# Attention with plain values and a separate output product, one of four key and query groups copied out by ScalarE, and the last sum on TensorE

## The diff under test

Wv and Wo are no longer folded. The values of a sequence are 16 heads of 64 columns; `weigh_values` multiplies them by the probabilities into two ring banks, ACT copies these out (`heads_out`), and `outputs` multiplies by Wo with all 128 rows. `map_values` does half the columns and comes before `outputs`. The last of the four key and query groups (queries) is copied out with its bias by ACT (`queries_out`, four instructions of 128x128) and no longer by DVE. In the combination three products with the identity, summed in PSUM, take the place of DVE's two additions. The remaining hunks rename semaphores, and bring Wv, Wo and the value bias into another order on the host.

```diff
 
             def keys_out(t):
-                for n in range(K4):
+                for n in range(K4 - 1):
                     dve.wait_ge(kc_s, K4 * t + n + 1)
...
             dve.wait_ge(high, 2)
-            dve.tensor_tensor(bmap[:, 1, :], maps, bmap[:, 0, :], ALU.subtract).then_inc(low, 1)
+            dve.tensor_tensor(bmap[:, 1, :], wv, bmap[:, 0, :], ALU.subtract).then_inc(low, 1)
...
+            def queries_out(t):
+                act.wait_ge(kc_s, K4 * (t + 1))
+                if early(t, 1):
+                    act.wait_ge(qld, 16)
+                else:
+                    act.wait_ge(sc_s, 2 * t)
+                for k in range(HK):
+                    head = (K4 - 1) * HK + k
+                    ins = act.activation(kp[:, head, :], ring[2][:, k, :], ACT.Identity, bias=biases[:, head:head + 1])
+                ins.then_inc(ka_s, 1)
...
                     if n == 0 and not early(t, 1):
-                        act.wait_ge(y_s, t)
+                        act.wait_ge(hc_s, t)
                     act.activation(pT[:, n * K4:(n + 1) * K4, :], ring[n][:, :, :], ACT.Copy).then_inc(pe_s, 1)
 
+            def heads_out(t):
+                act.wait_ge(hc_s, t + 1)
+                if not early(t, 1):
+                    act.wait_ge(y_s, t)
+                for n in range(2):
+                    act.activation(hv[:, n * K4:(n + 1) * K4, :], ring[n][:, :, :], ACT.Copy).then_inc(he_s, 1)
+
             def values_out(t):
-                for n in range(K4):
-                    act.wait_ge(vc_s, K4 * t + n + 1)
-                    act.activation(vp[:, n // 2, n % 2 * K4:(n % 2 + 1) * K4, :], ring[n % 3][:, :, :], ACT.Copy).then_inc(ve_s, 1)
+                for b in range(2):
+                    act.wait_ge(vc_s, 2 * t + b + 1)
+                    act.activation(vp[:, b, :, :], ring[2 * (1 - b)][:, :, :].rearrange("p k (n e) -> p (k n) e", e=DK), ACT.Copy).then_inc(ve_s, 1)
 
...
-            act.wait_ge(folded, 2)
-            act.activation(bmap[:, 0, :], maps, ACT.Copy).then_inc(high, 1)
+            act.wait_ge(vld, 16)
+            act.activation(bmap[:, 0, :], wv, ACT.Copy).then_inc(high, 1)
...
+                if not last:
+                    queries_out(t + 1)
+                if not first:
+                    heads_out(t - 1)
                 values_out(t)
...
-            pe.wait_ge(vld, 16)
-            for j in range(HP):
-                for r in range(2):
-                    n = r * HP + j
-                    mm = pe.matmul(maps[:, n * P:(n + 1) * P], wv[rows(r), j, :], wo[rows(r), j, :], start=True, stop=True)
             mm.then_inc(folded, 1)
...
-                        pe.wait_ge(ke_s, K4 * t + 1)
+                        pe.wait_ge(ke_s, (K4 - 1) * t + 1)
...
-            def map_values(t, u, last):
-                for n in range(K4):
-                    if n == 3:
-                        pe.wait_ge(ve_s, K4 * t + 1)
-                    elif not last:
-                        pe.wait_ge(ke_s, K4 * (t + 1) + 2 + n)
-                    b, cols = n // 2, slice(n % 2 * BANK, (n % 2 + 1) * BANK)
+            def map_values(t, u, first, last):
+                for b in range(2):
+                    if b == 0 and not last:
+                        pe.wait_ge(ka_s, t + 2)
+                    if b == 1:
+                        if first:
+                            pe.wait_ge(ke_s, (K4 - 1) * (t + 2))
+                        else:
+                            pe.wait_ge(he_s, 2 * t - 1)
                     toks = slice(b * S, (b + 1) * S)
                     for k, (cpart, bpart) in enumerate(((0, 0), (0, 1), (1, 0))):
                         for e in range(2):
-                            out = ring[n % 3][e * S:(e + 1) * S, :, :].rearrange("p j n -> p (j n)")
-                            mm = pe.matmul(out, cT[:, u, cpart, toks], bmap[:, bpart, e * HP * P + n % 2 * BANK:e * HP * P + (n % 2 + 1) * BANK],
-                                           start=(k == 0), stop=(k == 2))
+                            out = ring[2 * (1 - b)][e * S:(e + 1) * S, :, :].rearrange("p j n -> p (j n)")
+                            mm = pe.matmul(out, cT[:, u, cpart, toks], bmap[:, bpart, e * BANK:(e + 1) * BANK], start=(k == 0), stop=(k == 2))
                     mm.then_inc(vc_s, 1)
 
             def scores(t):
-                pe.wait_ge(ke_s, K4 * (t + 1))
+                pe.wait_ge(ke_s, (K4 - 1) * (t + 1))
+                pe.wait_ge(ka_s, t + 1)
...
+            def weigh_values(t, last):
+                pe.wait_ge(pe_s, 2 * (t + 1))
+                if not last:
+                    pe.wait_ge(ke_s, (K4 - 1) * (t + 3))
+                hold(pe, w["held_pe"])
+                for quad in range(H // 4):
+                    for b in range(2):
+                        toks = slice(b * S, (b + 1) * S)
+                        for r in range(2):
+                            for o in range(2):
+                                j = quad * 2 + o
+                                mm = pe.matmul(ring[r][rows(o), quad, toks], vp[rows(r), b, j, :], pT[rows(r), j, toks], start=True, stop=True)
+                mm.then_inc(hc_s, 1)
+
             def outputs(t, last):
-                pe.wait_ge(pe_s, 2 * (t + 1))
+                pe.wait_ge(he_s, 2 * (t + 1))
                 if last:
                     pe.wait_ge(x2_s, t)
                 else:
                     pe.wait_ge(xe_s, t + 3)
                     pe.wait_ge(fe_s, t + 3)
-                for j in range(HP):
-                    for b in range(2):
-                        toks = slice(b * S, (b + 1) * S)
-                        mm = pe.matmul(AO[toks, :], pT[:, j, toks], vp[:, b, j, :], start=(j == 0), stop=(j == HP - 1))
+                for m in range(HP):
+                    mm = pe.matmul(AO, hv[:, m, :], wo[:, m, :], start=(m == 0), stop=(m == HP - 1))
                 mm.then_inc(y_s, 1)
...
                 if not first:
+                    weigh_values(t - 1, last)
+                map_values(t, u, first, last)
+                if not first:
                     outputs(t - 1, last)
-                map_values(t, u, last)
 
             run_pairs(pe, T, body, TAIL)
             turn_probs(T - 1, 1)
+            weigh_values(T - 1, True)
             outputs(T - 1, True)
...
+        res, part = sb("c_results", [P, W, Q, 2, P]), sb("c_scaled", [P, W, 2, Q, P])
+        acc = c_.enter_context(nc.psum_tensor("c_sum_psum", [P, W, Q, P], F32))
...
+        @block.tensor
+        def _(pe):
+            def body(c, v, i, first, last):
+                own = acc[:, v, :, :].rearrange("p q n -> p (q n)")
+                if not (isinstance(c, int) and c < W):
+                    pe.wait_ge(fin, c - W + 1)
+                pe.matmul(own, w["ident"][:, :], w["shared"][:, at(c, Q), :].rearrange("p q n -> p (q n)"), start=True, stop=False)
+                pe.wait_ge(first_s, c + 1)
+                pe.matmul(own, w["ident"][:, :], part[:, v, 0, :, :].rearrange("p q n -> p (q n)"), start=False, stop=False)
+                pe.wait_ge(second_s, c + 1)
+                pe.matmul(own, w["ident"][:, :], part[:, v, 1, :, :].rearrange("p q n -> p (q n)"), start=False, stop=True).then_inc(both_s, 1)
+
+            run_tiles(pe, C, W, body)
+
         @block.vector
         def _(dve):
             def body(c, v, i, first, last):
                 u = v % 2
-                dve.wait_ge(first_s, c + 1)
-                dve.tensor_tensor(acc[:, u, :, :], part[:, v, 0, :, :], w["shared"][:, at(c, Q), :], ALU.add).then_inc(sum_s, 1)
-                dve.wait_ge(second_s, c + 1)
-                dve.wait_ge(sum_s, c + 1)
-                dve.tensor_tensor(acc[:, u, :, :], acc[:, u, :, :], part[:, v, 1, :, :], ALU.add).then_inc(both_s, 1)
                 dve.wait_ge(both_s, c + 1)
-                dve.tensor_reduce(top[:, u, :], acc[:, u, :, :], X, ALU.max, apply_absolute_value=True).then_inc(top_s, 1)
+                dve.tensor_reduce(top[:, u, :], acc[:, v, :, :], X, ALU.max, apply_absolute_value=True).then_inc(top_s, 1)
...
-                    ins = dve.scalar_tensor_tensor(o[:, v, q, :], acc[:, u, q, :], top[:, u, q:q + 1], tile_of(w["x2"], c, q), ALU.mult, ALU.add)
+                    ins = dve.scalar_tensor_tensor(o[:, v, q, :], acc[:, v, q, :], top[:, u, q:q + 1], tile_of(w["x2"], c, q), ALU.mult, ALU.add)
```

More of the change, by code:

```diff
@@ L96, in attention_block @@
     ident_ld = sem("identity_loaded")
-    folded, high, low = (sem(n) for n in ("maps_folded", "maps_high", "maps_low"))
+    folded, high, low = (sem(n) for n in ("out_bias_folded", "weights_high", "weights_low"))
     cst, spread, ydone = (sem(n) for n in ("constants_set", "value_bias_spread", "out_bias_ready"))
@@ L110, in attention_block @@
         "ln_stats", "ln_rstd", "x_normed", "x_high", "x_low", "x_biased", "ctx_high", "ctx_split"))
-    xT_s, xe_s, kc_s, ke_s, vc_s, ve_s = (sem(n) for n in (
-        "x_turned", "x_turned_out", "keys_mapped", "keys_out", "values_mapped", "values_out"))
```

(38 more changed lines are left out.)

## The computation

```python
x = x + xattn(_layernorm(x), ctx, ctx, boxes, ...)
x = x + ffn(_layernorm(x), ...)

# xattn
g = relu(einsum('bnmd,hd->bhnm', emb, Wg) + bg)        # emb: sines and cosines of log box distances
q, k, v = (queries @ Wq.T + bq), (keys @ Wk.T + bk), (values @ Wv.T + bv)   # split into 16 heads of 64
a = einsum('bhqd,bhkd->bhqk', q, k) / sqrt(64)
mn = softmax(log(clip(g, 1e-6)) + a)
out = einsum('bhqk,bhkd->bqhd', mn, v).reshape(b, nq, 1024)
return out @ Wo.T + bo

# ffn, the end of it
out = shared + combined                                # combined: the two experts, weighted
return out / (max(abs(out), -1) + 1e-6)
```

## Where the time went without the edit

| what | value |
|---|---|
| median of the runs | 1272.78 us |
| the profiled execution, its own time | 1274.53 us |
| its span in the trace | 1272.5 us |
| attention loop, 200 to 640 us: tiles, us for each | 42 tiles, 440 / 42 = 10.48 |
| two tiles (299.00 to 319.94): PE, DVE, ACT, POOL busy | 20.84, 18.79, 15.78, 11.62 of 20.94 us |
| granted TensorE clock in these two tiles | 1.00 |
| combination, ACT scaling (L1487, 128 instructions) | 38.5 us, 387 ns each |
| 1220 to 1272 us: PE, DVE, ACT busy, DMA share | 0.00, 44.94, 25.39 of 52 us, 0.55 |

### Its profile

One profiled execution on the slowest core, in us unless ns is written; L12 is line 12 of the kernel. 1 busy time (PEld: TensorE's weight loads), 2 busy tenths in 40 slices (PEclk: granted clock), 3 DMA queues, 4 the chain that ended last, 5 costly groups with the idle time before them and its releaser, 6 DMA issues. The chain is left out here.

```text
span 1272.5 us, 50221 instructions
## 1 busy us (share of the span) xinstructions
PE 1045.3 (82%) x18070; PEld 858.7 (67%) x18087; DVE 1015.9 (80%) x1952; ACT 861.9 (68%) x1608; POOL 696.5 (55%) x964
## 2 busy tenths in 40 slices
PE   2389999999999999999999945377697999999400
PEld 2368788878887878787878834255476888888300
DVE  6678898988888888898988745657566888888498
ACT  5467777777777777777777656397595556556273
POOL 3445555555656565655555426756671777777500
PEclk9589999999999999999999975588698999999855
DMA  3411111111111111111111052111222323332174
GB/s 106 159 47 33 35 32 33 32 34 30 34 30 34 30 34 30 34 30 34 30 34 28 16 158 67 47 34 35 74 64 66 87 83 88 85 86 68 55 216 135
DMA packets 96086, 75.91 MB, mean 60 GB/s; under 512 B 15875, under 2 KB 89604, under 8 KB 95636
## 3 DMA queue, kind: packets, MB, share of 16 engines
q1 hardware_dynamic: 87316, 58.18, 16.7%
q0 software_dynamic: 8704, 16.87, 4.3%
HBM read 47.77 MB, written 28.26 MB: 60 GB/s over the span
## 5 line engine op out<-in xcount | busy, mean ns | idle before, releaser
L300 POOL TENSOR_TENSOR logits<-logits,inverse_sums 128x512 f32<-128x512 f32 x128 | 136.2, 1085 | 183.1 <-DVE inverse_sums L516 183.1
L566 ACT ACTIVATE mapped_values<-ring_psum 128x512 f32<-128x512 f32 x256 | 152.8, 597 | 105.7 <-PE ring_psum L672 96.1
L856 POOL DMA_INDIRECT results_dram<-e_y,e_numbers x144 | 169.6, 1178 | 73.5 <-DVE e_y L827 50.0
L672 PE MATMUL ring_psum<-value_map_parts,ctxT_parts 128*64 128x512 bf16 x1536 | 178.4, 382 | 0.0
L1067 POOL DMA_INDIRECT slots_dram<-m_rows,rows_to_fill x128 | 132.3, 1034 | 77.8 <-issue 36.0
L400 DVE TENSOR_TENSOR keys_and_queries<-ring_psum,bias_cols 128x512 f32<-128x512 f32 x256 | 166.6, 684 | 7.6 <-PE ring_psum L658 7.6
L882 ACT ACTIVATE e_hidden<-e_up_psum,up_biases 128x256 f32<-128x256 f32 x288 | 112.8, 474 | 79.2 <-PE e_up_psum L920 69.7
L672 PEld LDWEIGHTS ring_psum<-value_map_parts,ctxT_parts 128*64 128x64 bf16 x1536 | 89.5, 111 | 65.1 <-issue 2.2
L493 DVE TENSOR_REDUCE row_maximum<-scores_and_gates_psum 128x8 f32<-128x512 f32 x128 | 82.5, 686 | 55.2 <-PE scores_and_gates_psum L686 55.2
L726 PE MATMUL out_psum<-mapped_values,probs_turned_sb 128*64 128x128 f32 x2048 | 125.9, 276 | 0.7 <-ACT probs_turned_sb L561 0.7
L726 PEld LDWEIGHTS out_psum<-mapped_values,probs_turned_sb 128*64 128x64 f32 x2048 | 110.5, 137 | 11.8 <-issue 10.8
(11 more groups left out here) (217 smaller groups left out, 3026.3 us busy)
## 6 DMA issues: line engine op xcount, KB each, us to landing
e_rows<-slots_dram SPq DMA_DIRECT2D x72, 129.0 KB, 2.1
c_results<-results_dram SPq DMA_DIRECT2D x16, 512.0 KB, 3.9
gate_sides_tile<-gate_sides_dram SPq DMA_DIRECT2D x256, 18.8 KB, 1.6
x_tile<-in_x SPq DMA_DIRECT2D x64, 64.0 KB, 1.8
ctxT_tile<-in_ctxT SPq DMA_DIRECT2D x64, 64.0 KB, 2.0
key_centres<-key_table_dram SPq DMA_DIRECT2D x64, 64.0 KB, 3.9
x_again<-in_x SPq DMA_DIRECT2D x64, 64.0 KB, 1.8
out<-c_out SPq DMA_DIRECT2D x16, 256.0 KB, 2.4
```

The lines of the kernel that those rows point to most:

```text
L300: pool.tensor_tensor(z[:, u, heads, :], z[:, u, heads, :], inv[:, u, heads].unsqueeze(2).to_broadcast([P, HP, S]), ALU.mult).then_inc(p_s, 1)
L566: act.activation(vp[:, n // 2, n % 2 * K4:(n % 2 + 1) * K4, :], ring[n % 3][:, :, :], ACT.Copy).then_inc(ve_s, 1)
L672: mm = pe.matmul(out, cT[:, u, cpart, toks], bmap[:, bpart, e * HP * P + n % 2 * BANK:e * HP * P + (n % 2 + 1) * BANK], start=(k == 0), st ...
L856: pool.indirect_dma_start(results, bass.IndirectOffsetOnAxis(idn[:, q, k:k + 1], 0), y[:, q, k, :], None, bounds_check=2 * T * P - 1, oob_ ...
```

## Forecast, written ahead of the run

In attention TensorE set the pace, but a new chain of ScalarE copies and TensorE products would bound each tile. The sum was 1272.8 + 18 - 17 - 2, about 1272 us, 8 times in 10 between 1246 and 1294.

## On the chip

New time over old: 1.0491, so slower.

The changed kernel takes 1335.76 us (median, 1335.05 to 1337.19) against 1273.35 us for the kernel before in the same comparison: a ratio of 1.0491, 95% interval 1.0473 to 1.0509. It is slower by 62 us, outside the range that was given. The profiled execution has a span of 1333.3 us; the granted clock is 1.00 in attention in both kernels.

The account below looks back on a forecast made before the run.

Parts of the forecast that it names:

- The chain on ScalarE: In attention, ScalarE's in-order copies and TensorE's products in series were to lose 0.3 us a tile, some 18 us overall.
- 1.0 for the output product: In each attention tile, the product with Wo was to take 1.0 us, about half of its 1.97.
- A slip in the sum: Over the attention loop, tiles of about 10.75 and 10.9 us against 10.48 were counted as some 18 us lost.
- A second term that was too small: In each attention tile, weighing the values by the probabilities was to take 0.6 us, half of the scores.
- TensorE was thought to shed 1.8 us a tile: In attention, halved value products and cheaper output products, less the weighing, were to relieve TensorE by about 1.8 us.
- The combination: After attention, 22 us of VectorE additions were to go; with the next limits, 17 us less was taken.
- The gain before the loop: Ahead of the attention loop, no longer folding Wv and Wo was to save perhaps 2 us.
- The clock: In attention, gaps on TensorE might lower its granted clock, giving about 1290 us; no separate chance was given.

## Afterwards

### Why the prediction was wrong

**The main cause of the outcome.** The kernel became 4.9% slower because TensorE now waits 1.42 us in each attention tile for ScalarE's copy of the queries, while its own work did not shrink: over two tiles it was busy 20.84 of 20.94 us before and 20.74 of 23.58 us after. With this copy given back to VectorE and all else kept, the kernel took 1265.78 us in place of 1335.76, a tile 10.52 us in place of 11.61, and TensorE's waits fell from 53.9 to 3.7 us in 440 us of attention.

**The chain on ScalarE was foreseen, and was there.** The prediction held that ScalarE reaches the query copies only behind the squares in even tiles and behind the exponential in odd ones, 5.61 and 5.74 us after its first copy of the tile, and that TensorE would idle for over a microsecond. The trace has 302.32 to 307.93, 5.61 us, in an even tile, 314.04 to 319.78, 5.74 us, in an odd one, and 1.35 and 1.49 us of idle time. Moving nothing but the sines behind the copies, which touches even tiles alone, brought those from 11.72 to 10.49 us and left the odd ones at 11.86; the kernel took 1300.23 us.

**The failed step: "1.0 for the output product".** The prediction put the output product at about half of its 1.97 us and gave no reason for it. The change does halve the count: 8 products take the place of 16. But the 16 had been 64 columns wide and ran two at a time on the two halves of the array (the profile shows them as `128*64`); the 8 new ones fill it (`128*128`) and run singly. Half the instructions at twice the width is nearly the same work: 1.97 us before, 2.05 after. The profile has two records for each of these products, so one record came every 1.97 / 32 = 0.06 us before and every 2.05 / 16 = 0.13 us after, though each passes 128 columns. An estimate for 128 columns from the combination, where a record of 512 takes 0.86 / 2 = 0.43 us, is 0.11 us; records 0.06 us apart must then have run side by side. No run separates this from the loading of the weights, which was busy about as long (1.73 us a tile before, 1.86 after). The Trainium skill, TensorEngine Tiling (Array Packing), Available Configurations, lists the array as two tiles with 128 rows and 64 columns, and as one with 128 columns. This trace agrees, with 32 records in 1.97 us before and 16 in 2.05 after.

The prediction put the even tile together from the chain between ScalarE and TensorE, at 10.75 us; it took 11.72. Its terms now: 5.61 to the end of the squares; then 1.08 to the end of the query wait (put at 1.2); 1.41 of value products (put at 1.3 with the head copy, which turned out to hide behind their first half); 1.98 for the output product (put at 1.0); 1.64 from the scores to the next first copy (put at 1.64). One term is wrong, by 0.98 us in each of 64 tiles, or 63 us, and 64 us is the distance from 1272 to 1335.8; the odd tile, put at 10.9 and measured at 11.86, misses by the same. With half of this product left out, which brings it to 1.16 us, near the size that had been assumed, the kernel took 1277.57 us, inside the range. A slip in the sum is small beside this: 10.75 and 10.9 us against 10.48 make 22 us over 64 tiles, where 18 were put in.

**A second term that was too small.** The weighing was put at 0.6 us, "half of the scores". It has as many products as the scores (both show 64 records a tile) and takes the same 1.16 us. So TensorE was thought to shed 1.8 us a tile; values, weighing and output product together went from 4.73 to 4.69 us. By the trace this second error cost nothing in the result, since the weighing ends at 307.65 us and TensorE then stands idle until ScalarE has copied the queries at 308.95; no run left the weighing out. But the two errors together hid that there was nothing to win: with the wait removed a tile takes 10.52 us, no less than the 10.42 of before.

**What was right.** The combination was put at 17 us less and became 16.4 us shorter, with the identity products, named among its next limits, as its limit at 2.57 us a chunk. The gain before the loop, put at 2 us, does not show: the first scores of attention start at 59.7 us in place of 56.5, and why is open. The clock, named as the way to a slower kernel, stayed at 1.00 in attention in spite of the idle time.

### What to carry to other kernels

When a product is regrouped, count how much of the array each instruction fills, not the instructions: here 16 half-wide products cost 1.97 us and 8 full ones 2.05. Before a copy is moved to a less busy engine, ask what stands ahead of it in that engine's order and who waits for the bank it frees: ScalarE was busy 15.8 of 20.9 us before the change and 17.4 of 23.6 after it, and still its copy came over a microsecond late in each tile. To relieve the engine next to the limit (VectorE lost a copy of 0.67 us a tile) brought nothing here, since the limit, TensorE, kept its work and got a new wait.

### What the runs showed of the hardware

Four ScalarE copies of 128x128 with a bias for each row out of PSUM take 1.12 us, nearly as much as two of 128x512 (1.09 us), though they move half of the data. The Trainium skill, ScalarE: Activation LUTs, What ACT_TABLE_LOAD costs, gives a fixed part of about 280 ns to an instruction with such a bias and 0.833 ns for each element of a row; an estimate from this is 387 ns for 128 elements. The trace is near it, with a mean of 360 ns.

In fp32 the profile lists two records for each product written in the kernel (16 for 8 output products, 64 for 32 weighings), so counts read from it are twice those of the code. In bf16 it lists one (12 for the 12 value products of a tile).

TensorE, idle 1.42 us out of every 11.8, kept a granted clock of 1.00, the higher of its two levels (2.4 GHz), through all of attention. In the combination it had been idle for 10.43 us ahead of its first product and for 3.10 us ahead of its second; the granted clock was 0.50 (1.2 GHz) from 1280 to 1288 us and 1.00 from 1290 to 1330 us, once its products followed each other without a gap. The second product took 2.08 us, the third 1.71, and those from 1290 us on 0.86.
